# Cross-attention and routed low-rank experts on one core: both row scales in one instruction, routing steps spread out, and one group of attention outputs issued ahead of turning the maxima

**Profiler page.** How to read it: one execution, slowest core, us unless ns; L and a number is a source line. 1 busy time by engine, 2 the same in 40 slices (tenths; PEclk the granted TensorE clock), 3 DMA queues, 4 the chain that set the end, 5 groups by cost and what they waited for, 6 DMA issues and landing times.

```text
span 250.9 us, 9225 instructions
## 1 busy us (share of the span) xinstructions
PE 232.4 (93%) x3458; PEld 177.7 (71%) x3458; DVE 209.5 (84%) x430; ACT 194.9 (78%) x414; POOL 206.7 (82%) x219
## 2 busy tenths in 40 slices
PE   7798969889999999999999999999999999998873
PEld 7685856658686777768686878686777768685641
DVE  2395867858989898989899998989898989979984
ACT  2758968779797979797988979797979796877561
POOL 6456889998899999999999999999999999664062
PEclk9999999979999999999999999999999999999999
DMA  7999365996995969896988989889959696202005
GB/s 242 334 270 223 154 125 132 159 272 201 170 249 128 231 155 222 179 185 222 208 213 151 248 179 228 170 212 163 246 141 213 105 180 57 88 4 86 3 36 215
DMA packets 71931, 43.88 MB, mean 175 GB/s; under 512 B 63176, under 2 KB 65224, under 8 KB 71888
## 3 DMA queue, kind: packets, MB, share of 16 engines
q1 hardware_dynamic: 71888, 43.30, 76.8%
HBM read 19.69 MB, written 8.39 MB: 112 GB/s over the span
## 4 chain that ended last, share of the span: by engine, by line
PE 73%; ACT 9%; DVE 6%; issue 5%; POOL 5%; POOLq 0%; DVEq 0%; ACTq 0%
PE T L1224 6%; PE D L1137 4%; PE D L1175 4%; PE S L1240 3%; PE T L1160 3%; PE T L1120 3%; DVE v_lo L549 3%; ACT v_hi L845 3%; PE S L1242 3%; PE S L1241 3%; PE T L1161 3%; PE D L1184 3%; PE T L1122 3%; PE D L1179 2%; PE T L1121 2%
## 5 line engine op out<-in xcount | busy, mean ns | idle before, releaser
L438 POOL TENSOR_TENSOR p_lo<-prob,p_hi 128x512 f16<-128x512 f32 x60 | 68.3, 1160 | 4.6 <-ACT p_hi L864 4.3
L559 DVE TENSOR_REDUCE nmax<-D 128x8 f32<-128x1024 f32 x32 | 39.2, 1224 | 1.4 <-PE D L1137 0.4
L858 ACT ACTIVATE prob<-D 128x512 f32<-128x512 f32 x64 | 38.1, 601 | 1.8 <-PE D L1184 1.8
L445 POOL TENSOR_TENSOR y_sb<-x_sb,o_sb 128x512 f32<-128x512 f32 x30 | 37.8, 1285 | 2.0 <-DVE o_sb L599 0.3
L864 ACT ACTIVATE p_hi<-prob 128x512 f16<-128x512 f32 x64 | 39.4, 647 | 0.0
L431 POOL TENSOR_TENSOR c_lo<-c_sb,c_hi 128x1024 f16<-128x1024 f32 x15 | 32.0, 2136 | 0.0
L403 POOL TENSOR_TENSOR x_lo<-x_sb,x_hi 128x1024 f16<-128x1024 f32 x14 | 30.0, 2143 | 1.3 <-ACT x_hi L799 1.3
L549 DVE TENSOR_TENSOR v_lo<-T,v_hi 128x512 f16<-128x512 f32 x32 | 21.9, 688 | 6.8 <-ACT v_hi L845 6.7
L1211 PE MATMUL O<-v_hi,p_hi 128*128 128x65 f16 x224 | 26.1, 195 | 1.5 <-POOL p_lo L438 0.9
L1212 PE MATMUL O<-v_lo,p_hi 128*128 128x65 f16 x224 | 26.1, 193 | 0.0
L837 ACT ACTIVATE g_hi<-T 128x512 f16<-128x512 f32 x32 | 19.2, 601 | 8.8 <-PE T L1122 8.8
(11 more groups left out here) (189 smaller groups left out, 851.0 us busy)
## 6 DMA issues: line engine op xcount, KB each, us to landing
x_sb<-in_x_dram SPq DMA_DIRECT2D x16, 512.0 KB, 3.9
c_sb<-in_ctx_dram SPq DMA_DIRECT2D x16, 512.0 KB, 4.7
out_dram<-o_out SPq DMA_DIRECT2D x15, 512.0 KB, 2.9
y_sb<-in_L_xattn_Wq_d_dram SPq DMA_DIRECT2D x1, 512.0 KB, 5.7
wqk_f<-in_L_xattn_W_qk_dram SPq DMA_DIRECT2D x1, 512.0 KB, 7.5
wv_f<-in_L_xattn_Wv_u_dram SPq DMA_DIRECT2D x2, 256.0 KB, 8.7
o_sb<-in_L_ffn_A_dram SPq DMA_DIRECT2D x1, 512.0 KB
y_sb<-in_L_ffn_Bw_dram SPq DMA_DIRECT2D x1, 512.0 KB, 11.6
```

Of the source, the lines that this page charges most:

```text
L438: nc.gpsimd.tensor_tensor(p_lo[:, g, :], prob[:, g, :], p_hi[:, g, :], ALU.subtract).then_inc(plo_ready4, 1)
L445: nc.gpsimd.tensor_tensor(y_sb[:, b % RING, half(k)], x_sb[:, b % RING, half(k)], o_sb[:, b % 2, half(k)], ALU.add).then_inc(y_ready2, 1)
L559: nc.vector.tensor_reduce(nmax[:, :, G4 * j:G4 * j + G4], D[:].rearrange("p z (h t) -> p z h t", t=P), AX.X, ALU.max, negate=True).then_in ...
L858: nc.scalar.activation(prob[:, g, :], D[:, g % 2, :], ACT.Exp, scale=SOFT).then_inc(prob_ready4, 1)
```

**Timings so far.**

| what | value |
|---|---|
| median of 3 runs | 252.61 us |
| the profiled execution, its span | 252.66 us, 250.9 us |
| busy in the span: PE, DVE, ACT, POOL | 232.4, 209.5, 194.9, 206.7 us |
| granted TensorE clock, mean | 0.992 of full |
| ACT waits for PE's turned maxima (L1146) | 10.5 us in 15 |
| DVE waits for `q_hi` before `q_lo` (L522) | 7.3 us in 15 |
| POOL waits for `squares` before its scale (L417) | 17.5 us in 14, longest 7.6 |

**Computes.**

```python
def layernorm(x, eps=1e-05):
    return (x - mean(x)) / sqrt(var(x) + eps)

# attention: 16 heads of 64, block by block
q   = layernorm(x) @ Wq_d                          # 128 columns
kv  = ctx @ Wkv_d                                  # 64 columns
s   = einsum('bnhl,bkl->bhnk', (q @ W_qk).reshape(b, n, 16, 64), kv) / sqrt(64)
o   = einsum('bhnk,bkhd->bnhd', softmax(s), (kv @ Wv_u).reshape(b, k, 16, 64))
y   = x + o

# experts: one of 8 is chosen, each of rank 16
z      = layernorm(y)
logits = z @ route_w.T
top, e = top_k(logits, 1)
h      = einsum('bsd,erd->bser', z, A)
out    = y + (one_hot(e) * top)[..., None] * h @ Bw
```

**Change tried.** The mean square of y is now accumulated into a third column of the tile that holds the variances of x, so that one POOL instruction adds EPS to both and one raises both to their powers, once in an iteration (`scales`). The turning of x's scale on PE (`row_scale`) goes from T to O and from ahead of the scores into the middle of the queries, and ACT's copy of it goes behind the two `v_high`. On DVE the first routing step goes between the reciprocals and the products of `attention_output`, the last one behind `v_low(i - 2, 0)`, and `q_low` behind `v_low(i - 2, 1)`. On ACT `y_turned_high(i - 4, 0)` goes ahead of `exp_high(i - 3, 1)`. On PE `outputs(i - 2, 2)` goes ahead of `maxima_turned(i - 1)`.

```diff
@@ gpsimd
-            def scale_x(b): ...
-            def scale_y(b): ...
+            def scales(bx, by):
+                of_x = live(bx) and bx >= 2
+                if not of_x and not live(by):
+                    return
+                cols = slice(0 if of_x else 1, 2 if live(by) else 1)
+                base, result = ln[:, 1, 0:2][:, cols], ln[:, 1, 2:4][:, cols]
+                if of_x:
+                    pool.wait_ge(x_stat, bx + 1)
+                    wait(pool, r_mm, bx - 2)
+                    count, slot = x_scaled(bx), bx % 2
+                if live(by):
+                    wait(pool, wh_ready, by)
+                    count, slot = y_scaled(by), (by + 1) % 2
+                if by < NB - 1:
+                    if live(by):
+                        pool.wait_ge(y_var, by + 1)
+                    nc.gpsimd.tensor_scalar(base, mv[:, slot, 1:3][:, cols], 1.0, EPS, ALU.mult,
+                                            ALU.add).then_inc(guarded, 1)
...
+                pool.wait_ge(guarded, count)
+                nc.gpsimd.tensor_tensor(result, base, powers[:, cols], ALU.pow).then_inc(scaled, 1)
@@ gpsimd, iteration
-                scale_y(i - 5)
+                scales(i - 2, i - 5)
...
-                scale_x(i - 1)
@@ vector, iteration
-                attention_output(i - 3)
-                route(i - 4)
+                attention_output(i - 3, i - 4)
+                route_tie(i - 4)
+                route_first(i - 4)
                 v_low(i - 2, 0)
+                route_weight(i - 4)
...
                 routed(i - 4)
                 q_scaled(i - 1)
-                q_low(i - 1)
                 if i != 2:
                     v_low(i - 2, 1)
+                q_low(i - 1)
@@ scalar, iteration
-                row_scale(i - 2)
...
                     v_high(i - 3, 1)
+                    row_scale(i - 2)
                     exp_full(i - 3, 1)
...
+                y_turned_high(i - 4, 0)
                 if i != 3:
                     exp_high(i - 3, 1)
-                y_turned_high(i - 4, 0)
@@ tensor, queries_of_parts
+                        if c == HC:
+                            row_scale(b)
@@ tensor, row_scale
-                    pe.wait_ge(r_ready, b - 1)
-                    freed(0, (out_ready2, b - 4), (glo_ready2, b - 1))
-                    nc.tensor.transpose(T[:, 0, 0:P], ln[:, 0, 2:3].broadcast_to([P, P]), ident[:]).then_inc(r_mm, 1)
+                    pe.wait_ge(scaled, x_scaled(b))
+                    pe.wait_ge(o_ready, b - 1)
+                    nc.tensor.transpose(O[:, 0, 0:P], ln[:, 1, 2:3].broadcast_to([P, P]), ident[:]).then_inc(r_mm, 1)
@@ tensor, iteration
-                maxima_turned(i - 1)
+                if i == 1:
+                    maxima_turned(0)
                 outputs(i - 2, 2)
+                if i != 1:
+                    maxima_turned(i - 1)
...
-                    row_scale(i)
                     scores(i - 1, 0)
```

More of the change, by code:

```diff
@@ L47, in xattn_ffn_kernel @@
     QS = 32.0
+    SD = 1.0 / E ** 0.5
+    WF = WS / AS ** 2
     SOFT = 1.0 / (WS * L ** 0.5)
@@ L111, in xattn_ffn_kernel @@
         ymean = sb("ymean", [P, 1], f32)
-        ysq = sb("ysq", [P, 2], f32)
         top = sb("top", [P, 4], f32)
@@ L135, in xattn_ffn_kernel @@
         bn = sb("bn", [P, 2, 6], f32)
-        mv = sb("mv", [P, 2, 2], f32)
+        mv = sb("mv", [P, 2, 4], f32)
         bn_last = sb("bn_last", [P, 2, 6], f32)
@@ L164, in xattn_ffn_kernel @@
         wq_mm, wqc_ready, wqhi_ready, wqlo_ready = (sem(n) for n in ("wq_mm", "wqc_ready", "wqhi_ready", "wqlo_ready"))
-        xhi_ready, xlo_ready, r_ready, r_mm, rbc_ready, qs_ready = (sem(n) for n in (
-            "xhi_ready", "xlo_ready", "r_ready", "r_mm", "rbc_ready", "qs_ready"))
+        xhi_ready, xlo_ready, scaled, r_mm, rbc_ready, qs_ready = (sem(n) for n in (
+            "xhi_ready", "xlo_ready", "scaled", "r_mm", "rbc_ready", "qs_ready"))
         xThi_in = [sem(f"xThi_in{n}") for n in range(2)]
@@ L180, in xattn_ffn_kernel @@
         pv_mm5, om_ready, o_ready = sem("pv_mm5"), sem("om_ready"), sem("o_ready")
-        y_ready2, y_mean, y_var, y_ln, y_scale = (sem(n) for n in (
-            "y_ready2", "y_mean", "y_var", "y_ln", "y_scale"))
+        y_ready2, y_mean, y_var, guarded = (sem(n) for n in ("y_ready2", "y_mean", "y_var", "guarded"))
         yT_mm2, yThi_ready2, yTlo_ready2 = sem("yT_mm2"), sem("yThi_ready2"), sem("yTlo_ready2")
@@ L227, in q_bank, with x_scaled, y_scaled, y_square @@
             return M[:, 0:P] if b < 2 else M[:, P:2 * P]
+        def x_scaled(b):
+            return b - 1
+        def y_scaled(b):
+            return b + 2
+        def y_square(b):
+            return mv[:, (b + 1) % 2, 2:3]
         def y_bank(b):
@@ L387, in second_x @@
                                         ALU.add, ALU.mult).then_inc(xn_ready, 1)
[L389 to L396, removed]
+            def scales(bx, by):
[16 more added lines that the diff above has]
+                                            ALU.add).then_inc(guarded, 1)
+                else:
+                    pool.wait_ge(last_stat, 1)
+                    nc.gpsimd.tensor_scalar(base, mv_last[:, 1:2], 1.0, EPS, ALU.mult,
+                                            ALU.add).then_inc(guarded, 1)
+                pool.wait_ge(guarded, count)
+                nc.gpsimd.tensor_tensor(result, base, powers[:, cols], ALU.pow).then_inc(scaled, 1)
             def x_low(b):
@@ L408, in query_weights @@
                 nc.gpsimd.tensor_tensor(wq_lo[:], wq_c, wq_hi[:], ALU.subtract).then_inc(wqlo_ready, 1)
[L410 to L424, removed]
             def c_low(b):
@@ L487, in _ @@
                 iteration(i)
-            scale_y(NB - 3)
+            scales(NB, NB - 3)
             residual(NB - 2, 0)
             residual(NB - 2, 1)
-            scale_y(NB - 2)
+            scales(NB, NB - 2)
             add_y(NB - 3, 0)
             add_y(NB - 3, 1)
-            scale_y(NB - 1)
+            scales(NB, NB - 1)
             add_y(NB - 2, 0)
@@ L504, in x_statistics @@
                     wait(dve, xn_ready, min(b - 1, 2))
-                    wait(dve, r_ready, b - 3)
+                    wait(dve, scaled, x_scaled(b - 2))
                     for k in range(2):
@@ L508, in x_statistics @@
                     dve.wait_ge(x_bn2, 2 * b + 2)
-                    nc.vector.bn_aggr(mv[:, b % 2, :], bn[:]).then_inc(x_stat, 1)
+                    nc.vector.bn_aggr(mv[:, b % 2, 0:2], bn[:]).then_inc(x_stat, 1)
             def y_turned_low(b, k):
@@ L582, in last_variance, with attention_output @@
                 nc.vector.bn_aggr(mv_last[:], bn_last[:]).then_inc(last_stat, 1)
-            def attention_output(b):
+            def attention_output(b, between=None):
                 if not live(b):
@@ L594, in attention_output @@
                 nc.vector.reciprocal(re, oe[:, :, :, HD]).then_inc(o_step2, 1)
+                if between is not None:
+                    route_top(between)
                 dve.wait_ge(o_step2, 2 * b + 2)
@@ L601, in attention_output, with logits @@
                     re.unsqueeze(3).broadcast_to([P, 2, OB, HD]), ALU.mult).then_inc(o_ready, 1)
-            def route(b):
[L604 to L617, removed]
+            def logits(b):
+                return proj_bank(b)[:, ER:HR]
@@ new lines, in tie, with route_top, route_tie @@
+            def tie(b):
+                return proj_bank(b)[:, 2 * P:2 * P + NX]
+            def route_top(b):
+                if live(b):
+                    dve.wait_ge(h_mm, b + 1)
+                    wait(dve, y_mean, min(b + 1, NB - 1))
+                    nc.vector.tensor_reduce(top[:, 0:1], logits(b), AX.X, ALU.max).then_inc(route4, 1)
+            def route_tie(b):
+                if live(b):
+                    dve.wait_ge(route4, 4 * b + 1)
+                    nc.vector.scalar_tensor_tensor(tie(b), logits(b), top[:, 0:1], prefer[:], ALU.is_equal,
+                                                   ALU.mult).then_inc(route4, 1)
@@ new lines, in route_first, with route_weight @@
+            def route_first(b):
+                if live(b):
+                    dve.wait_ge(route4, 4 * b + 2)
+                    nc.vector.tensor_reduce(top[:, 1:2], tie(b), AX.X, ALU.max).then_inc(route4, 1)
+            def route_weight(b):
+                if live(b):
+                    dve.wait_ge(route4, 4 * b + 3)
+                    nc.vector.tensor_scalar(rw[:], tie(b), top[:, 1:2], top[:, 0:1], ALU.is_equal,
+                                            ALU.mult).then_inc(route4, 1)
@@ L619, in routed @@
+            def route(b):
+                route_top(b)
+                route_tie(b)
+                route_first(b)
+                route_weight(b)
             def routed(b):
@@ L622, in routed @@
                 dve.wait_ge(route4, 4 * b + 4)
-                dve.wait_ge(y_scale, b + 1)
+                dve.wait_ge(scaled, y_scaled(b))
```

(25 more changed lines are left out.)

**Outcome.** Change in run time: +0.76%.

The kernel after takes 254.08 us (median of 7 runs, 253.62 to 255.03) against 252.61 us before (7 runs, 251.71 to 252.92). The ratio is 1.0076, with a 95% interval of 1.0058 to 1.0094: slower by 0.76%. The span of the profiled execution goes from 250.9 to 252.2 us.

A forecast was written before the change was run, and what follows sets the result against it. The prediction took PE to bound the steady part, busy 13.32 of 13.50 us. Gains of 0.5 us against 0.37 + 0.06 gave about 0.07 us less an iteration, 1 us over 14: 251.6 us, range 248.6 to 254.8.

The forecast's parts named there:

- The wait ahead of the turn: PE's wait for DVE's maxima before turning them; twelve matmuls of attention outputs were to cover it, gaining 0.1 us.
- the wait for the low part of v: About 0.15 us within the 0.63 us of PE's first transposes of y, which earlier DVE and ACT work may cover.
- 0.1 us of gain in front of the maxima: Ahead of the maxima, earlier work on DVE and ACT may cover some 0.05 to 0.1 us; entered as 0.1.
- 0.5 us booked: Sum of all time gained or covered in an iteration: 0.1 + 0.15 + 0.1 + 0.15 us.
- the later turn: On PE, twelve matmuls at 0.03 us put the turn and ACT's copy of the maxima back by 0.37 us.
- the 0.06 for other stalls: A loss of some 0.06 us an iteration, set against the gains without a named place.
- the row scale's copy leaving ACT's stretch: On ACT behind the copy of the maxima: taking the row scale's copy out gives back 0.15 us.
- The saving on POOL: One pair of small POOL instructions fewer, over 0.55 us an iteration; claimed to buy slack and almost no time.
- The other side: Turn's lateness lands wholly on ACT's stretch, nothing regained before it: 0.2 us an iteration more, 255.4 us; slower had chance 0.26.

The follow-up runs named there:

- kernel with both edits: Against the kernel after: first half of the values fills PE's wait before the last two heads, x_high goes ahead of the maxima copy; 253.80 us, ratio 1.0025.

**Why the prediction was wrong.**

The prediction was 251.6 us and slightly faster; the kernel takes 254.08 us, 0.76% slower. The time lies inside the range, the direction was missed.

**The main cause.** Putting twelve matmuls ahead of turning the maxima costs 0.32 us in each iteration, and all the rest of the change gives back only 0.16. With the turn put back alone the changed kernel takes 249.75 us; with the turn moved alone the old kernel takes 255.99 against 251.97. An iteration here is a loop through three engines with two parts:

| kernel | iteration | from the copy of the maxima to the first transposes of y | the rest |
|---|---|---|---|
| before | 13.45 | 4.36 | 9.09 |
| after | 13.61 | 4.20 | 9.41 |
| after, the turn put back | 13.29 | 4.20 | 9.09 |
| before, the turn moved | 13.77 | 4.36 | 9.41 |
| after, the turn six matmuls later still | 13.78 | 4.20 | 9.58 |
| after, PE's wait for the copy filled | 13.61 | 4.20 | 9.41 |
| after, the high part of x ahead of the copy | 13.38 | 4.00 | 9.38 |
| after, the last two together | 13.29 | 3.87 | 9.42 |

(us; the iteration is the distance of two copies of the maxima in the trace, so good to 0.01; the rest is the difference.) The second part is PE's work from the transposes to the turn. The first part of the first six kernels is set by ACT and DVE: copy, squares, x's high part, an exponential, v's high part, and then v's low part on DVE, which frees the bank for the transposes. In the kernel before, by DVE's timeline and the waits from 100 to 181 us (total us, times, longest):

```profile
123.20 0.69 DVE L549 TENSOR_TENSOR v_lo<-T,v_hi 128x512 f16<-128x512 f32 x1 [0.23 <-ACT v_hi L845]
```

```profile
PE T L1224 <- DVE v_lo L549: 1.1, 6, 0.2
```

With x's high part out of that stretch, PE's own work behind the copy sets the 4.00 us, and in the last kernel POOL's residual sets the 3.87. Work moved on PE from beside the first part to the second lengthens the loop by nearly its full length, even though PE has no more to do.

**The wait ahead of the turn was taken for 0.1 us; it was 0.05.** Twelve matmuls at 0.03 us are 0.37 us, and the second part grew by 0.32. So nearly all of the move was cost. The prediction put at 0.1 what twelve matmuls could cover, from the end of DVE's maxima (119.25 us) and the start of the turn in the chain (119.44). The turn's weights did wait for the maxima until 119.30, but till then PE was still streaming the matmuls before it, of which the last started only 0.24 us ahead of the turn and took 0.22 us of PE's time:

```profile
119.06 0.38 PE L1267 MATMUL T<-b_hi,w_lo 128*128 128x512 f16 x1
119.30 0.33 PE L1146 MATMUL M<-ident,nmax 128*128 128x128 f32 x1
```

**The failed step: the wait for the low part of v was counted as coverable.** Some 0.15 us of the 0.63 us of the first transposes of y were taken for that wait, to be covered by earlier work on DVE and ACT. The wait isn't in these 0.63 us, as the second transposes of y, which start 0.03 us behind the matmul before them, take 0.63 us too. It stands ahead of them, where the first part of the loop ends: from the start of the last matmul of the queries to that of the transposes it is 0.39 us in the old kernel and 0.25 in the changed one. These 0.14 us came only because ACT's stretch got shorter by the copy of the row scale, and that gain had been counted already, as 0.15 us: one gain was booked twice. Another 0.1 us of gain in front of the maxima didn't come either: with the turn put back the second part is 9.09 us, as before. Of the 0.5 us booked, 0.05 + 0.16 = 0.21 were there, against 0.37 for the later turn (the 0.06 for other stalls had no counterpart): 0.16 us more an iteration by these rounded terms. Over eleven iterations of the steady part it is 1.64 us, so 0.15 each.

**What was right.** All of the change but the later turn gave 0.16 us an iteration, as much as the first part of the loop got shorter. That is read as the row scale's copy leaving ACT's stretch, for which 0.15 was forecast: the copy held ACT from 120.98 to 121.13 us, and no run moved it alone. The saving on POOL bought nothing by itself: its busy time fell from 12.76 to 12.17 us an iteration, and its wait for the squares of y rose from 0.33 us to 1.18. The other side was named with its mechanism, that the lateness would land wholly on ACT's stretch, for 0.2 us an iteration and 255.4 us; it was 0.15 and 254.08. It deserved the larger chance, because the stretch already set the time before the change: in the old kernel the transposes waited for DVE's `v_lo`, and that for ACT's `v_hi`, as shown above.

**What the profile hides.** The new wait that can be seen, 0.27 us of PE for the copy of the maxima, isn't the cost by itself: with it filled by other work the iteration stayed at 13.61 us. And PE's busy time says nothing on it: 13.32 us of 13.50 before, 13.29 of 13.60 after. The prediction started from it and took PE alone for the bound, while 4.36 of the 13.45 us were set by ACT and DVE. The Trainium skill, "Perfetto Trace Analysis", section "Identifying the Most-Contended Engine", calls the matmul busy share no good measure of how close a kernel is to roofline, because matmuls are pipelined. The two traces here agree: PE shows over 97% in both, and an iteration of the changed kernel could still be made 0.3 us shorter without taking work from PE.

**What to carry to other kernels.**

In a software pipeline look for the loop that closes through several engines, and split the iteration where it changes engine. A move of work on one engine that fills a short wait costs nearly its whole length if it stands ahead of the instruction that starts another engine's unbroken stretch; count what is left between the handover and the point where the stretch comes back. Don't count a wait as coverable if it is the end of that same stretch, and test a visible wait by filling it before calling it the cause.

**What the runs showed of the hardware.**

TensorE's clock fell once or twice between 34 and 62 us in six of the eight traces, not always at the same place. Four windows of the kernel with x's high part moved ahead show it (column before the last two: granted clock; the two levels are 1.2 and 2.4 GHz, and 0.58 is a mix of both):

```profile
34.00:38.00 4.00, 1.98 (x45) 1.46 (x39) 3.15 (x4) 3.09 (x5) 3.17 (x3) 0.99 0.73 140
38.00:42.00 4.00, 3.82 (x29) 1.96 (x30) 1.60 (x4) 1.15 (x4) 3.54 (x5) 0.58 0.34 66
...
50.00:54.00 4.00, 2.01 (x39) 1.66 (x36) 1.61 (x2) 2.09 (x5) 3.65 (x3) 1.00 1.09 305
54.00:58.00 4.00, 3.85 (x30) 2.11 (x31) 2.50 (x8) 2.68 (x6) 2.60 (x4) 0.63 1.15 226
```

Both times PE had been busy for only about half of the four microseconds before. The Trainium skill, "TensorE: Matmul & The Clock Gate", section "Part 1: The HAM clock gate", says that the clock follows how busy PE has been; these two falls agree. It isn't so plain in every trace: in the kernel before PE was busy for 2.19 of the four microseconds from 34 us on and the clock stayed at 1.00 in the windows behind them, and it fell to 0.78 in the window from 50 us, behind one in which PE was busy for 3.02.

Of the 11 runs of the kernel before on the first chip, six had a mean clock of 1.0 and took 251.45 to 251.97 us, five had 0.992 or 0.993 and took 252.46 to 252.87: about 1 us. The trace of that kernel at 0.992 has one such drop. The kernel with both edits ran at 0.977 to 0.993, and its times go from 251.40 us at 0.993 to 255.41 at 0.977, so its total decides less than the length of its iteration. At 0.993 alone it took 251.40 to 252.45 us, and the kernel before 252.37 to 253.29 on the same chip. The clock doesn't explain the spread of the kernel with only x's high part moved: it took 251.81 us at a mean of 0.986 and 255.00 at 0.987, and what made the difference stays open.
